# A scan over two pairs at once, with its output inside it, and t stored by f

### What is the reference?

```python
x = x + conv_block(layernorm_c(x))      # 7x7 depthwise conv, layernorm, 64->256 gelu, 256->64
t = tokens(x)                           # per batch, T*F tokens of C numbers
Wx = layernorm(t) @ W.T                 # layernorm over the last axis of t
Wx = batchnorm(Wx) * gamma + beta       # mean and variance over all tokens
y_k = sigmoid(Wx_k + y_{k-1} @ V.T)     # a scan over the T*F tokens of each batch
x = from_tokens(t + y)
```

### Which lines change?

Each pair now has two streams of 32 steps instead of four of 16, and the chains of both pairs, four in all, take turns in one scan of 10 + 32 rounds instead of two scans of 10 + 16. Scratch tiles move within the two large buffers, and several rings become shorter.

t is laid out in DRAM by step: tile k holds what step k of every chain needs. For this ScalarE copies each t block into a collection of eight blocks (32 rows), and GpSimd stores a collection in eight pieces, one per block slot; a piece has runs of 32 numbers. The square of t is written over its PSUM bank. The first 30 output tiles are added on GpSimd, each when all four chains have made its step, the last two on VectorE.

The last blocks leave the loop: five of them get PSUM banks and result tiles of their own, and for the last four the factor is widened on GpSimd and turned on TensorE instead of going through DRAM.

```diff
-STREAMS = 4
+STREAMS = 2
+CHAINS = [(m, s) for m in range(NP) for s in range(STREAMS)]
...
-OUT_COLS = 1024
-OUT_RING = 11
-LATE_TILES = 8
+OUT_COLS = B * STREAMS * ROWS2
+OUT_TILES = STRETCH
+OUT_RING = 15
+VECTOR_TILES = 2
...
         def main_steps(eng, body):
-            for s in range(STREAMS):
-                body(s, 0)
-            with rolled(eng, 1, STRETCH, MAIN_STEP) as i:
+            for m, s in CHAINS:
+                body(m, s, 0)
+            with rolled(eng, 1, STRETCH - 1, MAIN_STEP) as i:
                 for k in range(MAIN_STEP):
-                    for s in range(STREAMS):
-                        body(s, i + k)
+                    for m, s in CHAINS:
+                        body(m, s, i + k)
+            for m, s in CHAINS:
+                body(m, s, STRETCH - 1)
...
-                n = u - 4
-                if has(n):
-                    sp.wait_ge(t_ready, n + 1)
-                    kk = (k - 4) % T_RING
-                    sp.dma_start(t_blocks[n // TILE_BLOCKS, n % TILE_BLOCKS], t_tiles[kk]).then_inc(t_stored[kk], 16)
...
+            def store_piece(n, half, piece):
+
+                m, t2 = block_cols(n)
+                if piece == 0:
+                    pool.wait_ge(t_collected, n + C_BLOCKS)
+                e, s, part = piece // 4, piece // 2 % 2, piece % 2
+                k_at = part * STRETCH // 2
+                at = e * F + s * STRETCH + k_at
+                pool.dma_start(t_rows[m * 2 + e, s, :, k_at:k_at + STRETCH // 2, bass.ds(t2, C_ROWS)],
+                             collected[:, half, at:at + STRETCH // 2, :]).then_inc(t_stored[half], 16)
...
+                piece = (k - 11) % C_BLOCKS
+                n = u - 11 - piece
+                if has(n) and (not isinstance(u, int) or u < LAST) and not (isinstance(n, int) and n >= BLOCKS - C_BLOCKS):
+                    store_piece(n, (k - 11 - piece) // C_BLOCKS % 2, piece)
             pool.wait_ge(r_zeroed, 1)
             slots(pool, blocks)
+            for n in (BLOCKS - 2, BLOCKS - 1):
+                blocks(n + 5, n + 5)
+            for piece in range(C_BLOCKS):
+                store_piece(BLOCKS - C_BLOCKS, 1, piece)
 
             pool.wait_ge(bn_var, 1)
             pool.tensor_tensor(bn[:, 5:6], bn[:, 4:5], half[:, 0:1], ALU.pow).then_inc(bn_r, 1)
...
-            for s in range(STREAMS):
-                pool.wait_ge(state_ready[s], COUNTS[s] + 1)
-            for j in range(PAIR_TILES):
+            for j in range(OUT_TILES - VECTOR_TILES):
                 pool.wait_ge(tile_in[j % OUT_RING], j // OUT_RING * 16 + 16)
-                add_states(pool, out_tile[:, j % OUT_RING, :], 0, j).then_inc(tile_sum[0], 1)
-            compare(pool, 0).then_inc(differ0, 1)
+                for lane, (m, s) in enumerate(CHAINS):
+                    pool.wait_ge(state_ready[lane], COUNTS[s] - (STRETCH - 1 - j))
+                add_states(pool, out_tile[:, j % OUT_RING, :], j).then_inc(tile_sum, 1)
...
+                n = u - 4
+                if has(n):
+                    act.wait_ge(t_ready, n + 1)
+                    if past(n, UNROLL) and (k - 4) % C_BLOCKS == 0:
+                        act.wait_ge(t_stored[(k - 4) // C_BLOCKS % 2], (n // UNROLL) * 128)
+                    nc.scalar.activation(collect(n, k - 4), by_row(t_tile[:, (k - 4) % 2, :]), ACT.Copy).then_inc(
+                        t_collected, 1)
                 n = u - 5
                 if has(n):
                     act.wait_ge(t_summed, n + 1)
                     reused(act, t_summed2, n, 1)
-                    nc.scalar.activation(t_square, bank_t[:], ACT.Square).then_inc(t_squared, 1)
+                    nc.scalar.activation(bank_t[:], bank_t[:], ACT.Square).then_inc(t_squared, 1)
...
+            def last_normalise(n):
+                dve.wait_ge(t_collected, n + 1)
+                if direct(n):
+                    dve.wait_ge(r_spread, n - DIRECT + 1)
+                    factors = (bank_y if n % 2 == 0 else bank_o)[:]
+                else:
+                    dve.wait_ge(r_in[n % 2], (n // 2) * 32 + 32)
+                    factors = r_wide[:, n % 2, :]
```

More of the change, by code:

```diff
@@ L166, in build @@
         ones = sb("ones", [P, 2 * BT])
[L168 to L171, removed]
+        sum1, sum2, sum1_b = (
+            arena[:, at:at + 2 * COLS].rearrange("p (i q) -> p i q", i=2)
+            for at in range(sums_at, sums_at + 6 * COLS, 2 * COLS))
+        conv_acc = arena[:, 26 * BLOCK:30 * BLOCK].rearrange("p (i c n) -> p i c n", i=2, c=QUAD)
         r_conv = sb("r_conv", [P, NP, 2 * ROWS2])
@@ L213, in build @@
         conv_out = [bank_h[k // 2][:, (k % 2) * 512:(k % 2) * 512 + 2 * ROWS2] for k in range(CONV_RING)]
-        pre = [bank_h[s // 2][:, (s % 2) * 512:(s % 2) * 512 + ROWS_COLS] for s in range(STREAMS)]
+        last_wx = dict(zip(range(BLOCKS - 5, BLOCKS), [bank_w[:]] + [bank_h[k // 2][:, k % 2 * 512:k % 2 * 512 + BLOCK] for k in range(4)]))
+        last_norm = dict(zip(range(BLOCKS - 5, BLOCKS), [t_norm, y_scaled, x_tile[:, 0, :], x_tile[:, 1, :], t_norm]))
+        pre = [bank_h[s // 2][:, (s % 2) * 512:(s % 2) * 512 + ROWS_COLS] for s in range(len(CHAINS))]
         x_first_in = [sem(f"x_first_in{k}") for k in range(PIECES)]
@@ L238, in build @@
         bn_sums, bn_total, bn_var, bn_r, bn_ready = (sem(f"bn_{n}") for n in ("sums", "total", "var", "r", "ready"))
-        state_ready = [sem(f"state_ready{s}") for s in range(STREAMS)]
-        vy_done = [sem(f"vy_done{s}") for s in range(STREAMS)]
-        pre_ready = [sem(f"pre_ready{s}") for s in range(STREAMS)]
+        state_ready = [sem(f"state_ready{s}") for s in range(len(CHAINS))]
+        vy_done = [sem(f"vy_done{s}") for s in range(len(CHAINS))]
+        pre_ready = [sem(f"pre_ready{s}") for s in range(len(CHAINS))]
         differ, differ_t, flag_ready = sem("differ"), sem("differ_t"), sem("flag_ready")
@@ L244, in build @@
         tile_out = [sem(f"tile_out{k}") for k in range(OUT_RING)]
-        late_in = [sem(f"late_in{k}") for k in range(LATE_TILES)]
-        late_out, differ0 = sem("late_out"), sem("differ0")
-        tile_sum = [sem(f"tile_sum{m}") for m in range(NP)]
+        tile_sum, last_sum = sem("tile_sum"), sem("last_sum")
         re_tile_in, re_tile_sum, re_tile_out = sem("re_tile_in"), sem("re_tile_sum"), sem("re_tile_out")
@@ L255, in block_cols, with wx_blocks, direct @@
             return n // PAIR_BLOCKS, (n % PAIR_BLOCKS) * BT
-        LAST = BLOCKS + 8
-        LOOP_FROM, LOOP_TO = 2 * T_RING, BLOCKS
+        LAST = BLOCKS + 3
+        DIRECT = BLOCKS - 4
+        LOOP_FROM, LOOP_TO = UNROLL, BLOCKS
         AHEAD = 2
         LATE_SUM, LATE_VAR, LATE_ROOT, LATE_INVERSE = 2, 3, 4, 5
-        def wx_block(u):
-            return u - 8
+        def wx_blocks(u):
+            return [u - 8] if has(u - 8) else []
         def ring(n, k, size):
             return (n if isinstance(n, int) else k) % size
+        def direct(n):
+            return isinstance(n, int) and n >= DIRECT
         def slots(eng, body):
@@ L273, in slots @@
                 body(u, u)
-            with rolled(eng, LOOP_FROM, LOOP_TO, T_RING) as i:
-                for k in range(T_RING):
+            with rolled(eng, LOOP_FROM, LOOP_TO, UNROLL) as i:
+                for k in range(UNROLL):
                     body(i + k, k)
@@ L396, in blocks @@
                 n = u - 7
-                if has(n):
+                if has(n) and not direct(n):
                     kk = (k - 7) % 4
-                    if not has(n + 1):
+                    if direct(n + 1):
                         sp.wait_ge(t_normed, n - 1)
@@ L405, in blocks @@
                                      ).then_inc(r_in[kk % 2], 16)
+                n = u - 1
+                if has(n):
+                    reused(sp, t_ready, n, 2)
+                    sp.dma_start(x_tile[:, (k - 1) % 2, :], x_blocks[n]).then_inc(x_tile_in[(k - 1) % 2], 16)
             slots(sp, blocks)
-            for k in range(T_RING):
-                sp.wait_ge(t_stored[k], 16 * BLOCKS // T_RING)
+            for half in range(2):
+                sp.wait_ge(t_stored[half], 16 * C_BLOCKS * BLOCKS // UNROLL)
             sp.wait_ge(wx_kept, BLOCKS)
@@ L418, in store_tile @@
             def store_tile(j):
[L419 to L420 removed]
+                if j < OUT_TILES - VECTOR_TILES:
+                    sp.wait_ge(tile_sum, j + 1)
+                else:
+                    sp.wait_ge(last_sum, j - (OUT_TILES - VECTOR_TILES) + 1)
                 sp.dma_start(out[j], out_tile[:, j % OUT_RING, :]).then_inc(tile_out[j % OUT_RING], 16)
             def load_behind(j):
[L425 removed]
+                if j + OUT_RING < OUT_TILES:
                     sp.wait_ge(tile_out[j % OUT_RING], j // OUT_RING * 16 + 16)
                     load_tile(j + OUT_RING)
[L429 removed]
+            for j in range(OUT_TILES):
                 store_tile(j)
@@ L432, in _ @@
                     load_behind(j - LOAD_LAG)
[L434 to L441, removed]
```

(134 more changed lines are left out.)

202 lines of the change are left out of this document (111 added, 91 removed).

### What does the profiler show before the change?

One profiled execution on the slowest core, in us unless ns is written; L12 is line 12 of the kernel. 1 busy time (PEld: TensorE's weight loads), 2 busy tenths in 40 slices (PEclk: granted clock), 3 DMA queues, 4 the chain that ended last, 5 costly groups with the idle time before them and its releaser, 6 DMA issues.

```text
span 809.8 us, 14745 instructions
## 1 busy us (share of the span) xinstructions
PE 743.5 (92%) x3403; PEld 455.0 (56%) x3403; DVE 653.4 (81%) x1123; ACT 471.5 (58%) x811; POOL 148.9 (18%) x94
## 2 busy tenths in 40 slices
PE   7799999899999999999999999999999849999960
PEld 7798888788888733444444443444444316556530
DVE  5866999999952678888888888888888748888888
ACT  5326566345444576666666666565666426888860
POOL 0000000000000012322323232323223300009900
PEclk9989999999999999999999999999999958999995
DMA  9886665556666525544344444444444316007988
GB/s 382 270 323 160 162 163 155 133 143 164 165 160 163 146 79 152 148 127 149 133 143 130 144 131 145 135 143 136 141 141 133 105 47 278 1 0 269 418 337 350
DMA packets 66218, 137.77 MB, mean 170 GB/s; under 512 B 15632, under 2 KB 15760, under 8 KB 64912
## 3 DMA queue, kind: packets, MB, share of 16 engines
q1 hardware_dynamic: 66192, 137.48, 52.8%
HBM read 103.62 MB, written 33.82 MB: 170 GB/s over the span
## 4 chain that ended last, share of the span: by engine, by line
PE 67%; DVE 15%; issue 7%; SPq 4%; DMA 3%; ACT 2%; POOL 1%; DVEq 0%; ACTq 0%; POOLq 0%
PE bank_h L1106 16%; PE bank_h L1147 13%; PE bank_o L1162 13%; PE bank_h L1201 10%; PE bank_w L1155 7%; DVE arena L707 4%; DVE conv_acc L707 3%; PE bank_y L1137 3%; PE bank_t L1129 3%; SPq L355 2%; DVE bank_h L992 1%; PE bank_w L1075 1%; DVE arena L324 1%; DVE field L769 1%; DMA arena<-in_taps 1%
## 5 line engine op out<-in xcount | busy, mean ns | idle before, releaser
L1106 PE MATMUL bank_h<-field,arena 128*128 (+1 forms) x1024 | 224.2, 380 | 4.3 <-ACT arena L566 3.7
L1106 PEld LDWEIGHTS bank_h<-field,arena 128*128 128x128 f32 x1024 | 193.1, 189 | 34.5 <-issue 5.9
L511 POOL TENSOR_TENSOR arena<-t_var,half 128x8 f32<-128x8 f32 x64 | 105.2, 1643 | 546.4 <-DVE t_var L910 546.4
L620 ACT ACTIVATE arena<-bank_h,b_all 128x1024 f32<-128x1024 f32 x128 | 136.4, 1132 | 0.0
L1147 PE MATMUL bank_h<-y_t,w_c 64*128 64x512 f32 x512 | 127.3, 616 | 0.8 <-ACT arena L620 0.8
L563 ACT ACTIVATE field<-bank_h,dwb 128x256 f32 (+1 forms) x128 | 61.1, 477 | 111.9 <-PE bank_h L1106 111.9
L1162 PE MATMUL bank_o<-arena,w_s 128*64 128x512 f32 x512 | 124.0, 605 | 0.0
L634 ACT ACTIVATE arena<-bank_t 128x512 f32<-128x512 f32 x64 | 38.2, 597 | 132.5 <-DVE t_sum L926 132.5
L992 DVE SCALAR_TENSOR_TENSOR bank_h<-field,bn,bank_h 128x256 f32<-128x256 f32 (+1 forms) x228 | 94.5, 464 | 16.7 <-PE bank_h L1201 15.0
L1155 PE MATMUL bank_w<-arena,w_diag 128*128 128x512 f32 x128 | 76.5, 681 | 11.8 <-DVE arena L938 6.8
L959 DVE SCALAR_TENSOR_TENSOR arena<-bank_o,cols,arena 128x512 f32<-128x512 f32 x64 | 48.1, 751 | 39.8 <-PE bank_o L1162 39.8
(11 more groups left out here) (121 smaller groups left out, 840.5 us busy)
## 6 DMA issues: line engine op xcount, KB each, us to landing
arena<-in_taps SPq DMA_DIRECT2D x256, 137.0 KB, 2.9
arena<-in_x_blocks SPq DMA_DIRECT2D x64, 256.0 KB, 2.8
t_dram<-arena SPq DMA_DIRECT2D x64, 256.0 KB, 2.9
arena<-r_dram SPq DMA_DIRECT2D x128, 128.0 KB, 2.9
field<-in_xa SPq DMA_DIRECT2D x6, 2080.0 KB, 16.2
arena<-t_dram SPq DMA_DIRECT2D x24, 512.0 KB, 6.2
out<-arena SPq DMA_DIRECT2D x24, 512.0 KB, 4.1
field<-in_xa SPq DMA_DIRECT2D x4, 1040.0 KB, 8.0
```

What stands on the lines that cost most here:

```text
L511: pool.tensor_tensor(r, t_var[:, (k - 5) % 4, :].rearrange("p (t g) -> p t g", g=2), half[:].rearrange("p (t g) -> p t g", g=2), ALU.pow). ...
L620: nc.scalar.activation(hidden[:, kk % 2, q, :], bank_h[q][:], ACT.Gelu_apprx_tanh, bias=b1_all[:, q:q + 1]).then_inc(gelu_done, 1)
L1106: last = pe.matmul(conv_out[j], tap_ring[:, j, s * TAP_STEP:s * TAP_STEP + P], shifted(s)[:, 2 * m:2 * m + 2, c, 0:ROWS2], start=(s == 0), ...
```

### How fast was the old version?

| | before |
|---|---|
| time, median of 3 (lowest to highest) | 811.39 us (811.36 to 811.98) |
| the profiled execution: its time / its span | 811.61 us / 809.8 us |
| TensorE busy | 743.5 us (92%) |
| VectorE busy | 653.4 us (81%) |
| ScalarE busy | 471.5 us (58%) |
| GpSimd busy | 148.9 us (18%) |
| DMA | 66,218 packets, 137.77 MB, mean 170 GB/s |
| mean granted TensorE clock | 0.962 |

### What happened to the run time?

Run time went down by 4.2%.

| | before | changed |
|---|---|---|
| time, median (lowest to highest) | 811.38 us (810.08 to 811.98) | 775.96 us (774.62 to 781.33) |
| ratio to before, with its 95% interval | | 0.9578 (0.9531 to 0.9625) |
| the profiled execution: time / span | 811.61 / 809.8 us | 775.65 / 774.0 us |
| TensorE / VectorE / ScalarE / GpSimd busy | 743.5 / 653.4 / 471.5 / 148.9 us | 720.7 / 618.0 / 494.9 / 250.3 us |
| mean granted TensorE clock | 0.962 | 0.979 |

The two spans differ by 35.8 us. Four instants that both kernels have cut them into five parts: the last addition of x to a block has ended; the last block's statistics after the matmul with W have ended; the scan's first addition begins; its last sigmoid ends.

What follows compares the result with a forecast made beforehand. TensorE was taken to pace the block stage and a chain of latencies the scan. From 811.4 us: block stage +3, way to the scan -4, scan -21.5, tail -13, giving 776 us, range 757 to 835.

Steps and rivals of the forecast that it cites:

- The scan: Scan of both pairs: a chain of latencies, 42 rounds of 2.18 us take 91.5 us instead of 113, 21.5 less.
- The tail: Adds and stores after the scan: 13 us remain instead of 25.8, 13 less.
- at 2.47 us each, above a round of 2.18, they end about 9 us after the scan: Output during the scan: 30 tiles added on GpSimd from the first main round; a store then takes 4 us more.
- The way to the scan: Between blocks and scan: about 8 us saved on the last five blocks, counted as 4 because of the store pieces.
- The direct path of the last blocks: Between blocks and scan: the last five blocks no longer go through DRAM one behind another, about 8 us saved.
- the last eight store pieces stand ahead of GpSimd's part of the normalisation, so I count 4: Before the scan: pieces ahead in GpSimd's queue reduce the saving of about 8 us to 4.
- The block stage: Blocks paced by TensorE: ScalarE's extra copy should fit, GpSimd's store pieces nearly fit; 3 us allowed.
- The strongest way to the other side: Block stage: issuing 2,048 runs exceeds GpSimd's 4 us or crowds out broadcasts; 84 us more, time 857; slower overall 0.32.

### Why was the prediction right in its total and wrong in two of its terms?

The prediction was 776 us, and 775.96 were measured. That is closer than its terms were and is luck: what follows the scan came out 4.8 us better than forecast and the way to the scan 5.6 us worse. The main cause of the outcome is shown: the scan became 22.0 us shorter, 112.8 to 90.8, and what follows it 17.8 us shorter, 25.8 to 8.0; together 39.8 us, of which 4.0 were lost ahead of the scan, so that the spans differ by 35.8.

**The scan, forecast 21.5 us shorter, measured 22.0.** The reading was that a round is a chain of latencies that four chains share, so that 52 rounds of 2.18 us become 42. It was right, and it was tested: an extra matmul in every round behind the fourth chain's left a main round at 2.15 us, while the same one ahead of the first chain's made it 2.27, by lying on that chain. With one pair alone scanned, half the steps, the one round at a granted clock of 1.00 took 2.13 us. The rounds saved are warm-up rounds, ten of about 2.04 us in the kernel before. Most of the rest is the passage from the first pair to the second, where one round took 3.35 us. What the prediction did not have is the clock: with one pair alone it was 0.50 in almost the whole scan, and a round took 2.65 us, so the four chains also keep TensorE at the full clock.

**The tail, forecast 13 us shorter, measured 17.8.** The step that failed here is "at 2.47 us each, above a round of 2.18, they end about 9 us after the scan". The tiles took 2.0 to 2.4 us each on GpSimd, 2.15 at their pace in the scan, so that the last of them was done at 764.8, 1.3 us before the scan's end. The sum was off as well: 30 tiles of 2.47 us, begun after the first of 32 rounds of 2.18, end 6.5 us after the scan and not 9. Only two tiles on VectorE and the comparison are left, 8.0 us. The 2.47 came from an addition of the same size but with another order of elements; what made it faster was not tried. That the work has to lie inside the scan was shown with all additions put behind it: the joint scan alone then took 836.0 us, 24 us more than the kernel before.

**The way to the scan, forecast 4 us shorter, measured 1.6 us longer.** The direct path of the last blocks was sized well: 8 us forecast, 8.8 measured, 23.3 to 14.5 us. The failed step is "the last eight store pieces stand ahead of GpSimd's part of the normalisation, so I count 4". The danger was named and its cost taken as 4 us; it was 10.4, so it took more than the whole saving. GpSimd was through with seven pieces as the input of its power (a small step of the batch normalisation that the scan waits for) arrived, but stood 9.8 us before it could issue the eighth, and the power waited behind, 11.0 us in all. With the power put ahead of the eighth piece the kernel took 767.35 us, with the last eight pieces issued by SyncE 765.92; their scans started 11.1 and 10.5 us earlier. So, by the medians, 8.6 to 10.0 us more could have been gained by taking this one small instruction out from behind the pieces.

**The block stage, 3 us allowed, 2.4 measured.** This agreement is luck too, since the 3 us were allowed for the pieces and these cost nothing that the trace shows. ScalarE's copy and GpSimd's pieces fitted: outside two stalls a block took 5.71 us in both kernels. The strongest way to the other side, 2,048 short runs that overrun GpSimd's 4 us or the DMA engines, did not come about: a piece takes GpSimd 1.19 us, and the DMA share rose from 0.43 to 0.61. The loss is two stalls of VectorE, each at the jump back to the start of its loop: 3.07 and 3.06 us, where the kernel before took 0.29 to 0.36 at each of its jumps. Each set the blocks back by 2.6 us, of which 0.9 were made up again, and the blocks had started 1.0 us earlier. The loop holds 16 blocks per turn instead of eight. That its length is the cause was not tested.

The Trainium skill, page "Perfetto Trace Analysis", section "Per-instruction lifecycle: what the profiler-reported window actually captures", says that the window of a DMA issued from GpSimd ends when its descriptors are written, not when the data has moved. The trace agrees: 1.19 us in the row of a piece, and 4.6 us at the median from issue to landing.

### What carries over to other kernels?

Where chains of a recurrence take turns and the round is the latency of one of them, count rounds, not steps: work that isn't on a chain goes into the gaps at no cost, and fewer, longer streams save their repeated warm-up. Move the output into such a scan only if its transfers and additions keep the pace of a round; here both did, the additions with nothing to spare (2.15 us a tile, a round of 2.15), and with the output behind it the better scan was a loss. Before several DMAs are put in an engine's queue, look at what small instruction stands behind them and who waits for it. When a loop's body is made longer, look at the time of its jump back on each engine.

### What did the runs show of the hardware?

GpSimd issued seven DMAs of 2,048 runs of 128 bytes back to back in 8.1 us, and the eighth only 17.9 us after the first. The distance was 17.9 us in each of the six traces in which GpSimd issued all eight, also where another instruction stood between the seventh and the eighth. In the changed kernel the landings of the seven came from 658.7 to 672.3 us, and the eighth was issued at 672.7: after the last of them, not after the first. A limit on how much GpSimd may have outstanding may lie behind this, but one that gives way only when everything has landed; neither it nor its size was tested. The Trainium skill, page "DMA: Bandwidth & Descriptors", section "SWDGE vs HWDGE vs iDMA", says that GpSimd's descriptors go into rings in SBUF that the DMA engines drain. No run here shows those rings.

Stores in runs of 128 bytes moved at 122 to 126 GB/s with the DMA engines nearly or fully busy (share 0.91 to 1.01), and at 142 to 143 GB/s (share 0.90) where SyncE had issued them; the loads and stores of whole output tiles moved at about 400.

With two chains instead of four TensorE was granted 0.50 of its clock in all but 3.4 us of the scan, and half the work took longer than all of it: 109.0 us against 90.8.

VectorE stood 3.1 us at the jump back of a loop of 16 blocks and 0.3 us at that of a loop of eight. ScalarE, GpSimd, TensorE and SyncE took 0.13 to 0.31 us at theirs, in both kernels.
